# Reads of a delta recurrence moved from VectorE to GpSimd in half chunks, with small operands of the step in PSUM

## The edit

GpSimd does the reads of all chunks but the last, in halves of 8 steps: a product with q, two folding additions in place and a last addition that writes the read. VectorE keeps the last chunk. The squares, their sum, and the use of the power move to 6, 7 and 12 steps after the end of a chunk (from 2, 3 and 5), and the later stages move by one step or two, with `LEAD` from 28 to 29. GpSimd takes the norm's small power of a chunk ahead of the next chunk's power. `outer` and `err` move from SBUF to PSUM, and each chunk's part of `kbt` is copied to PSUM by VectorE and read there. Fillers go to halves of banks 0 and 1 and have 256 columns, six a step for t < S and four after, in place of two of 512. To free bank 7, the transposes at the start of the block use other banks.

```diff
-def keep_busy(nc, K, out, n):
+def keep_busy(nc, K, out, n, start=True):
 
 
     for _ in range(n):
-        nc.tensor.matmul(out, K.identb[:, :], K.bandmask[:, :, :].rearrange("p a k -> p (a k)"), start=True, stop=True,
+        nc.tensor.matmul(out, K.identb[:, :], K.bandmask[:, 0:out.shape[-1] // S, :].rearrange("p a k -> p (a k)"), start=start, stop=True,
                          skip_group_check=True)
...
-    LEAD = 28
+    LEAD = 29
     FIRST = CH + LEAD
+    X_BANKS = (4, 5, 6, 3)
+    SQUARED = 6
+    HALF = CH // 2
     WINDOW = S + CH + LEAD
-    LAST_T = S + 47
-    FILL_FROM = CH + 14
+    LAST_T = S + 48
+    FILL_FROM = CH + 15
...
-        err = sb("r_err", [P, 2, HD])
-        outer, decayed = sb("r_outer", [P, 2, HD, HD]), sb("r_decayed", [P, 2, HD, HD])
+        decayed = sb("r_decayed", [P, 2, HD, HD])
+        outer = K.bank[7][:, 0:2 * HD * HD].rearrange("p (h a c) -> p h a c", h=2, c=HD)
+        err = K.bank[7][:, 128:128 + 2 * HD].rearrange("p (h c) -> p h c", h=2)
+        kb_near = K.bank[7][:, 144:144 + CH * 2 * W].rearrange("p (t h w) -> p t h w", h=2, w=W)
...
                 pool.wait_ge(s["half"], 1)
+                pool.wait_ge(s["q_scaled"], 1)
+
+                def read(i):
+
+                    steps, ahead = slice(i * HALF + 1, (i + 1) * HALF + 1), 6 * i
+                    pool.wait_ge(s["step"], 8 * ((i + 1) * HALF + 1))
+                    for h in range(2):
+                        hv = hist[:, steps, h, :, 0:HD]
+                        g.tensor_tensor(out=hv, in0=hv, in1=q_of(h, i * HALF, HALF), op=ALU.mult).then_inc(s["folded"], 1)
+                    for w in (HD // 2, HD // 4):
+                        for h in range(2):
+                            pool.wait_ge(s["folded"], ahead + (1 if w == HD // 2 else 3) + h)
+                            g.tensor_tensor(out=hist[:, steps, h, :, 0:w], in0=hist[:, steps, h, :, 0:w],
+                                            in1=hist[:, steps, h, :, w:2 * w], op=ALU.add).then_inc(s["folded"], 1)
+                    for h in range(2):
+                        pool.wait_ge(s["folded"], ahead + 5 + h)
+                        g.tensor_tensor(out=vv[:, h, :, i * HALF:(i + 1) * HALF].rearrange("p c t -> p t c"),
+                                        in0=hist[:, steps, h, :, 0], in1=hist[:, steps, h, :, 1],
+                                        op=ALU.add).then_inc(s["reads"], 1)
                 for c in range(NCH + 1):
                     if c < NCH:
-
+                        for i in range(2 * c, 2 * c + 2) if c < NCH - 1 else ():
+                            read(i)
+                    if c:
+
+                        pool.wait_ge(s["var"], c)
+                        if c > 1:
+                            pool.wait_ge(s["rstd_mm"], c - 1)
+                        g.tensor_tensor(out=rstd[:, :], in0=var[:, :], in1=half[:, 0, 0:2], op=ALU.pow).then_inc(s["rstd"], 1)
+                    if c < NCH:
                         pool.wait_ge(s["read_sums"], c + 1)
                         g.tensor_scalar(ms[:, :, :], ms[:, :, :], 1.0 / HD, 1e-6, ALU.mult, ALU.add).then_inc(s["mean_sq"], 1)
                         pool.wait_ge(s["mean_sq"], c + 1)
@@ -701,23 +733,18 @@
                             pool.wait_ge(s["o_ready"], c)
                         g.tensor_tensor(out=inverse[:, :, :], in0=ms[:, :, :], in1=half[:, :, :],
                                         op=ALU.pow).then_inc(s["o_inverse"], 1)
-                    if c:
-
-                        pool.wait_ge(s["var"], c)
-                        if c > 1:
-                            pool.wait_ge(s["rstd_mm"], c - 1)
-                        g.tensor_tensor(out=rstd[:, :], in0=var[:, :], in1=half[:, 0, 0:2], op=ALU.pow).then_inc(s["rstd"], 1)
...
                     if t < WINDOW - CH // 2:
-                        keep_busy(nc, K, K.bank[7][:, :], 2)
-                    c = chunk_at(t, 16)
+
+                        if t == FILL_FROM:
+                            keep_busy(nc, K, half_bank(0, 1), 1)
+                            keep_busy(nc, K, half_bank(1, 1), 1)
+                        keep_busy(nc, K, half_bank((n // CH + 1) % 2, 1), 6 if t < S else 4, start=False)
+                    c = chunk_at(t, 17)
...
-                    c = chunk_at(t, 2)
+                    c = chunk_at(t, SQUARED)
                     if c >= 0:
-                        act.wait_ge(s["reads"], 2 * (c + 1))
+                        act.wait_ge(s["reads"], 4 * (c + 1) if c < NCH - 1 else 4 * c + 2)
...
                         if t:
                             dve.wait_ge(s["step"], (t - 1) * 8 + 7 + h)
+                        if t % CH == 0 and h == 0:
+                            V.tensor_copy(kb_near[:, :, :, :], kbt[:, t:t + CH, :, :]).then_inc(s["k_near"], 1)
+                        if t % CH == 0:
+                            dve.wait_ge(s["k_near"], t // CH + 1)
                         V.tensor_tensor(out=prod[:, h, :, :], in0=hist[:, t, h, :, :],
-                                        in1=kbt[:, t, h, :].unsqueeze(1).to_broadcast([P, HD, W]),
+                                        in1=kb_near[:, t % CH, h, :].unsqueeze(1).to_broadcast([P, HD, W]),
                                         op=ALU.mult).then_inc(s["step"], 1)
...
-                    c = chunk_at(t, 0)
-                    if c >= 0:
-                        dve.wait_ge(s["q_scaled"], 1)
-                        dve.wait_ge(s["step"], 8 * min(t + 1, S))
-                        weigh(c)
-                    c = chunk_at(t, 1)
-                    if c >= 0:
-                        read(c)
-                    c = chunk_at(t, 3)
+                    if t == S:
+                        dve.wait_ge(s["step"], 8 * S)
+                        weigh(NCH - 1)
+                    if t == S + 1:
+                        read(NCH - 1)
+                    c = chunk_at(t, SQUARED + 1)
                     if c >= 0:
                         dve.wait_ge(s["read_sq"], c + 1)
                         if c:
                             dve.wait_ge(s["o_inverse"], c)
                         V.tensor_reduce(ms[:, :, :], osq[:, :, :, :].rearrange("p h c t -> p h t c"), AX.X,
                                         ALU.add).then_inc(s["read_sums"], 1)
-                    c = chunk_at(t, 5)
+                    c = chunk_at(t, SQUARED + 6)
                     if c >= 0:
                         dve.wait_ge(s["o_inverse"], c + 1)
                         V.tensor_tensor(out=o[:, c, :, :, :], in0=vv[:, :, :, c * CH:(c + 1) * CH], in1=heads(inverse[:, :, :]),
                                         op=ALU.mult).then_inc(s["o_ready"], 1)
-                    c = chunk_at(t, 18)
+                    c = chunk_at(t, 19)
...
-                    c = chunk_at(t, 25)
+                    c = chunk_at(t, 27)
...
```

More of the change, by code:

```diff
@@ L546, in recurrences @@
     names = ("k_sq", "k_fold", "k_squares", "k_std", "k_inverse", "k_scaled", "q_sq", "q_fold", "q_squares", "q_std",
-             "q_inverse", "q_scaled", "out_W", "w_loaded", "wt_done", "wt_evac", "later", "decayed", "step", "weighed",
+             "q_inverse", "q_scaled", "out_W", "w_loaded", "wt_done", "wt_evac", "later", "decayed", "step", "weighed", "k_near", "folded",
              "reads", "read_sq", "read_sums", "mean_sq", "o_inverse", "o_ready", "stored", "loaded", "x_turned", "xT", "ctx_loaded",
@@ L714, in _ @@
                     for j in range(BC):
-                        last = nc.tensor.transpose(K.bank[4 + c][:, j * S:(j + 1) * S], K.x[:, c * BC + j, :], K.ident[:, :])
+                        last = nc.tensor.transpose(K.bank[X_BANKS[c]][:, j * S:(j + 1) * S], K.x[:, c * BC + j, :], K.ident[:, :])
                     last.then_inc(s["x_turned"], 1)
                 pe.wait_ge(s["w_loaded"], 16 * (len(WN) + 2))
-                for i in range(len(WN)):
+                for i in range(len(WN) - 1):
                     nc.tensor.transpose(K.bank[i // 4][:, (i % 4) * D:(i % 4 + 1) * D], wraw[:, i, :], K.ident[:, :])
                 pe.wait_ge(s["xT"], 1)
+                nc.tensor.transpose(K.bank[4][:, 128:128 + D], wraw[:, len(WN) - 1, :], K.ident[:, :])
                 nc.tensor.transpose(K.bank[4][0:3, 0:64], s1[:, :], K.ident[0:64, 0:64])
@@ L727, in _ @@
                     for j in range(BC):
-                        last = nc.tensor.transpose(K.bank[4 + c][:, j * S:(j + 1) * S], K.xn[:, c * BC + j, :], K.ident[:, :])
+                        last = nc.tensor.transpose(K.bank[c][:, j * S:(j + 1) * S], K.xn[:, c * BC + j, :], K.ident[:, :])
                     last.then_inc(s["ctx_turned"], 1)
@@ L749, in _ @@
                                          start=True, stop=False, skip_group_check=True)
-                    c = chunk_at(t, 17)
+                    c = chunk_at(t, 18)
                     if c >= 0:
@@ L762, in _ @@
                                          skip_group_check=True).then_inc(s["centered"], 1)
-                    c = chunk_at(t, 20)
```

(19 more changed lines are left out.)

## The computation

```python
def step(state, inp):                       # gated delta rule, 16 heads of 8
    q_t, k_t, v_t, g_t, b_t = inp
    state = state * jnp.exp(g_t)[..., None, None]
    v_err = (v_t - jnp.einsum('bhkv,bhk->bhv', state, k_t)) * b_t[..., None]
    state = state + jnp.einsum('bhk,bhv->bhkv', k_t, v_err)
    o_t = jnp.einsum('bhkv,bhk->bhv', state, q_t) * scale
    return (state, o_t)
...
normed_reads = _rmsnorm(reads, mnorm_scale).reshape(b, s, d)
fused = jnp.concatenate([normed_reads, normed_p20], axis=-1)
projected = fused @ out_W + out_b
return jax.nn.sigmoid(gate_in) * projected
...
x = x + _L0_attn_ref(_layernorm(x, axis=-1), ...)
x = x + _L0_xattn_ref(_layernorm(x, axis=-1), ctx_1024, ctx_1024, ...)
...
def step(carry, xs):                        # in _L0_xattn_ref
    r, state = carry
    qt, kt, vt = xs
    r = decay * r + kt * vt
    retained = (qt * r).reshape(B, D)
    inp = retained @ Wi.T + bi
    gate = jax.nn.sigmoid(inp @ Wg.T + bg)
    blended = gate * state + (1.0 - gate) * inp
    state = jnp.tanh(blended @ A.T + inp @ Bm.T)
    out = state @ Wo.T + bo
    return ((r, state), out)
```

## The kernel as it stood

| what | value |
|---|---|
| profiled execution's own time; span of its trace | 852.36 us; 850.6 us |
| DVE, PE, ACT, POOL busy, whole span | 620.1, 586.7, 407.3, 187.0 us |
| 240 to 271 us: DVE, PE, ACT, POOL busy of 31 us | 26.61, 21.80, 13.15, 6.35 us |
| granted TensorE clock, 145 to 176 us | 0.56 |
| granted TensorE clock, 240 to 271 us | 0.73 |
| granted TensorE clock, 384 to 411 us | 0.95 |
| start of the chunk's power on GpSimd, four chunks in a row | 217.11, 249.34, 280.82, 312.42 us |

### Profiler output for the unedited kernel

One profiled execution on the slowest core, in us unless ns is written; L12 is line 12 of the kernel. 1 busy time (PEld: TensorE's weight loads), 2 busy tenths in 40 slices (PEclk: granted clock), 3 DMA queues, 4 the chain that ended last, 5 costly groups with the idle time before them and its releaser, 6 DMA issues. The chain is left out here.

```text
span 850.6 us, 14410 instructions
## 1 busy us (share of the span) xinstructions
PE 586.7 (69%) x4953; PEld 315.9 (37%) x4978; DVE 620.1 (73%) x2057; ACT 407.3 (48%) x855; POOL 187.0 (22%) x235
## 2 busy tenths in 40 slices
PE   2798311227767767779724679998899995899363
PEld 1345211113434434445521336666433331455211
DVE  6688599889789889765377646775568885554787
ACT  3524234334434434422326356665578884477253
POOL 6800000220220220220000020001069993103000
PEclk9999855557678677769855777999789997899756
DMA  2000950000000000000010000000000000000001
GB/s 74 0 1 0 301 133 17 13 0 14 13 0 14 13 1 13 14 7 7 1 50 0 1 2 3 4 5 2 0 1 1 1 1 0 1 2 2 1 0 50
DMA packets 36684, 16.21 MB, mean 19 GB/s; under 512 B 21571, under 2 KB 34435, under 8 KB 36227
## 3 DMA queue, kind: packets, MB, share of 16 engines
q1 hardware_dynamic: 36610, 15.29, 7.1%
HBM read 10.05 MB, written 5.24 MB: 18 GB/s over the span
## 5 line engine op out<-in xcount | busy, mean ns | idle before, releaser
L540 PE MATMUL ps<-bandmask,identb 128*128 128x512 bf16 x377 | 130.4, 444 | 12.9 <-DVE r_minus_A L1013 9.5
L834 ACT ACTIVATE r_decayed<-r_hist,gb 128x64 f32<-128x64 f32 x256 | 75.0, 340 | 114.4 <-DVE r_hist L998 113.5
L738 PE MATMUL ps<-ctrl_W,WT 128*128 128x16 f32 x254 | 56.8, 301 | 39.5 <-DVE ctrl_W L1007 38.8
L738 PEld LDWEIGHTS ps<-ctrl_W,WT 128*128 128x128 f32 x254 | 49.2, 236 | 89.8 <-DVE ctrl_W L1007 87.2
L540 PEld LDWEIGHTS ps<-bandmask,identb 128*128 128x128 bf16 x400 | 43.8, 138 | 48.4 <-issue 39.7
L1997 DVE TENSOR_REDUCE tops<-ps 128x8 f32<-128x1024 f32 x32 | 39.2, 1224 | 18.2 <-PE ps L1883 18.2
L868 ACT ACTIVATE ctrl_W<-ps 128x16 f32<-128x16 f32 x128 | 23.3, 182 | 54.2 <-PE ps L738 51.1
L1976 POOL TENSOR_TENSOR t_halves<-t_e 128x512 f32<-128x512 f32 x32 | 40.7, 1272 | 30.5 <-ACT t_e L1947 29.9
L984 DVE TENSOR_TENSOR r_prod<-r_hist,r_kbt 128x72 f32<-128x72 f32 x256 | 47.1, 224 | 0.1
L698 POOL TENSOR_SCALAR r_ms<-r_ms 128x32 f32<-128x32 f32 x8 | 2.1, 258 | 201.4 <-DVE r_ms L1033 201.4
L998 DVE TENSOR_TENSOR r_hist<-r_decayed,r_outer 128x64 f32<-128x64 f32 x256 | 45.3, 216 | 0.4 <-DVE r_hist L998 0.4
(11 more groups left out here) (413 smaller groups left out, 1380.4 us busy)
## 6 DMA issues: line engine op xcount, KB each, us to landing
qkv_dram<-f_qkv SPq DMA_DIRECT2D x3, 1024.0 KB, 6.4
heads_k<-qkv_dram SPq DMA_DIRECT2D x1, 1024.0 KB, 8.9
heads_v<-qkv_dram SPq DMA_DIRECT2D x1, 1024.0 KB, 9.4
heads_q<-qkv_dram SPq DMA_DIRECT2D x1, 1024.0 KB, 5.2
o_dram<-heads_q SPq DMA_DIRECT2D x8, 128.0 KB, 1.7
r_oT<-o_dram SPq DMA_DIRECT2D x8, 128.0 KB, 2.9
out_dram<-x_res SPq DMA_DIRECT2D x4, 256.0 KB, 2.6
xnT<-in_L_ffn_w_dram SPq DMA_DIRECT2D x2, 256.0 KB, 3.6
```

The source lines that it names most:

```text
L540: nc.tensor.matmul(out, K.identb[:, :], K.bandmask[:, :, :].rearrange("p a k -> p (a k)"), start=True, stop=True, skip_group_check=True)
L738: nc.tensor.matmul(step_cols(n), K.wt["L0_xattn_A"], gs[:, n % 2, :], start=False, stop=True, skip_group_check=True).then_inc(s["fed"], 1)
L834: nc.scalar.activation(decayed[:, h, :, :], hist[:, t, h, :, 0:HD], ACT.Copy, scale=gam[:, h, t:t + 1]).then_inc(s["decayed"], 1)
```

## On the chip

The edit saved 4.5% of the run time.

The changed kernel takes 814.42 us (median of 4 runs, 812.71 to 816.37) against 852.76 us (850.76 to 854.45) before in the same comparison: a ratio of 0.9552, 95% interval 0.9527 to 0.9576, or 38 us less. The forecast was 814 us.

The account below looks back on a forecast made before the run. VectorE was taken to set the pace of the joint stage, at 1.18 us a step. The terms -33 -22 +4 +10 +3 summed to -38 us, giving 814 us, range 800 to 836.

Parts of the forecast that it names:

- reads taken off VectorE: Joint stage, seven of eight chunks: weighing and reducing the reads leaves VectorE, 4.7 us a chunk, 33 us less.
- waiting for the power: Joint stage: VectorE idles 27.7 us before using GpSimd's 5.43 us power; five steps between sum and use save 22 us.
- a copy to PSUM: Joint stage, each chunk: a copy of 128x288, an estimated 0.45 us, adds 4 us in all.
- slower steps with PSUM operands: Delta recurrence: PSUM operands charged 20 ns a link, four links a step over 128 steps, adding 10 us.
- waits on late reads: Second half chunk of GpSimd's reads, due by step 6, about 6 us after it may start: 3 us allowed for waits.
- The strongest way to slower: GpSimd's short runs take twice as long, VectorE's step slows 0.25 us, ScalarE stalls steps: about 864 us; slower had chance 0.07.
- 5 us a half chunk: GpSimd's time for the reads of a half chunk, from 1272 ns for 128x512; 10 us a chunk, with the powers 17 us.
- the forecast's 25: Joint stage: the new period of a chunk, some 25 us, inside which GpSimd's 17 us of work would fit.

## Afterwards

### Why the prediction was right

**The sum.** The forecast, 38 us less, was made of -33 us of reads taken off VectorE, -22 us of waiting for the power, +4 us for a copy to PSUM, +10 us for slower steps with PSUM operands, and +3 us for waits on late reads. The kernel went from 852.76 to 814.42 us. The direction and the total held. Both large terms were there: in seven chunks 32.9 us of reads and 24.1 us of waiting for the power left VectorE. But each brought less than it took away. With the reads on VectorE and the operands in SBUF, so that only the later schedule, the order of the powers and the fillers were changed, the kernel took 835.54 us: 17 us gained, where the forecast had 22. The reads on GpSimd and the PSUM operands together brought the other 21 us, where the forecast, less its three costs, had 16. That these errors cancel to within 0.4 us of 814 is luck.

**The main cause.** VectorE sets the pace of the interleaved recurrences, and the change takes two things off it at once. Reads: with all of them back on VectorE and nothing else undone the kernel took 838.52 us, 24 us more. The wait for GpSimd's power: with the power used three steps earlier it took 839.42 us, 25 us more. These two losses add up to more than the whole gain, so they overlap and are not shares of it: beside GpSimd's reads the earlier use is also held up by them (4.0 us). In seven chunks VectorE's busy time fell from 188.48 to 168.56 us and its idle time from 32.9 to 16.8 us: 31.0 us of waits for the power and for the gate went and some 14 us of other waits came.

**What made it possible.** This the forecast had not seen: the operands in PSUM were taken as a cost of 10 us. With `outer`, `err` and `kbt` in SBUF and the reads on GpSimd the kernel took 865.28 us, slower than before the change. VectorE operations with two sources in SBUF then took up to 1.44 us a pair under GpSimd's products, against 0.35 us. With the reads on VectorE the same move of operands cost 3.0 us (838.52 against 835.54 us). So it is worth 51 us or -3 us, by whether GpSimd does the reads. The three operands were moved together; which of them is needed in PSUM was not tried. The strongest way to slower named in the forecast, steps slowed while GpSimd works, for 864 us, is near what happens without PSUM; its other half, that GpSimd needs twice as long on short runs, did not come true.

The Trainium skill, "SBUF — State Buffer", section "Who interferes with whom", says that a VectorE instruction with two SBUF inputs contends with a GpSimd instruction that reads SBUF, and that one with at most one such input, outside the two-port modes, does not. The trace agrees: 0.93 against 0.17 us for the gating product, which has two, and 1.16 us for a whole undisturbed step in which no operation of the delta rule has more than one.

**The term that was not there: 20 ns for each of a step's four dependent links with PSUM operands, 10 us.** It measured nothing: an undisturbed step takes 1.16 to 1.17 us, and took 1.18 us before. The first product of a step took 222 ns with a source in PSUM and 224 without; the reduction that writes PSUM 227 against 217 ns, which the pace of the step does not show.

**GpSimd's time.** The forecast had 5 us a half chunk from a later product of 128x512 at 1272 ns. It measured 5.2 us in an undisturbed half chunk (2.35 for the products, 2.27 for the folds, 0.61 for the last additions) and up to 5.7 us where VectorE held it up, so the short runs of 8, 4 and 2 elements did not double it. The 3 us for late reads were not needed: they ended 3.6 us before ScalarE used them in the chunk shown, and in seven chunks ScalarE has no recorded wait for GpSimd. A chunk took 26.5 us (185.32 us over seven) against the forecast's 25.

**What was given back.** Moving 33 us of reads brought 24 us net. The operations of VectorE that kept two SBUF sources are held: over seven chunks the gating product took 5.2 us more, the product with the power 1.8 us more, the sum behind the gate 0.6 us more, 7.6 us in all. This is most of the difference. The new waits, 5.6 us for the projection, 4.7 for tanh and 3.5 for the decayed state, are not part of it: with all reads back on VectorE they were 8.3, 1.5 and 5.4 us. They came with the later schedule and the fillers, and are why the 31.0 us of waits that went brought only some 17. With 1024 in place of 1536 filler columns a step the wait for the projection was 4.0 us and the kernel took 812.04 us, so the larger fillers explain little of it; what does was not tried further.

**The clock.** The granted clock of those chunks rose from 0.69 to 0.88, towards the level of 2.4 GHz. It is not the cause of what the reads and the operands bring: with smaller fillers it was 0.79 and the kernel took 812.04 us, and with the larger fillers but reads and operands as before the change it was 0.81 and the kernel took 835.54 us, 23 us apart at about the same clock. What part of the first 17 us comes with the rise from 0.69 to 0.8 is open.

### What to carry to other kernels

Before moving work from VectorE to GpSimd, list the VectorE instructions that will run beside it and count their sources in SBUF: beside GpSimd's products and folding additions here those with two were held, mostly until the GpSimd instruction ended, and operations with one source moved to PSUM were not. Test the two moves together, since either alone can lose: here reads on GpSimd cost 30 us with the operands in SBUF (865.28 against 835.54) and gained 24 us with them in PSUM. And place the use of a long GpSimd result by its measured duration: with three steps less between a power of 5.43 us and its use the kernel was 25 us slower for the same work.

### What the runs showed of the hardware

- A VectorE operation of 0.17 us took up to 1.17 us beside a GpSimd product of about 1.2 us with two sources in SBUF. GpSimd is held too when VectorE's operation comes first, by less: its two products took 2.35 us undisturbed and 2.61 us where a VectorE operation of 0.41 us with two SBUF sources began just as the second was due.
- GpSimd's power, 5.43 us on 128x32, did not hold these operations up, though it too reads SBUF: the 15 gating products that began under it in seven chunks took 0.17 to 0.18 us. The Trainium skill, "SBUF — State Buffer", section "SBUF: two separate sides", has the shared pair locked for the whole instruction; for the products the trace agrees (0.93 to 1.17 us), for the power the measured 0.17 us decides, and it does not fit.
- A source in PSUM did not lengthen VectorE's small operations that write SBUF (222 against 224 ns for 128x72, 215 ns either way for 128x64); results written to PSUM added 8 to 10 ns (225 and 227 against 217 ns), and the step became no longer.
